# Flamingo gated block on 8 cores: 72 warm-up matmuls in four places, and the gates spread by a matmul

### What does this kernel compute?

```python
def attend(x, w1, w2):                      # both weights are ctx_1024, [32, 256, 512]
    h = einsum('eth,efh->etf', x, w1)
    return einsum('etf,efh->eth', gelu(h, approximate=True), w2)

def ffn(x, w_fc, b_fc, w_proj, b_proj):     # hidden width 2048
    h = einsum('bsk,nk->bsn', block_quant(x), block_quant(w_fc)) + b_fc
    h = gelu(h, approximate=False)
    return einsum('bsk,nk->bsn', block_quant(h), block_quant(w_proj)) + b_proj

x = x + tanh(g_xattn[0]) * attend(layernorm(x), ctx_1024, ctx_1024)
x = x + tanh(g_ffn[0]) * ffn(layernorm(x), w_fc, b_fc, w_proj, b_proj)
```

### Which lines change?

TensorE now runs 20 warm-up matmuls, a matmul that spreads the two gates to 128 partitions of PSUM, and 36 more warm-up matmuls ahead of the first turn, and 8 behind each of the first two turns. The gates come by two DMAs of one value each into one partition. ScalarE takes their Tanh from PSUM. VectorE sets a row of ones first. All else keeps its order.

```diff
@@ -36,7 +36,7 @@
 LN1_OF = {m: n for n, tiles in enumerate(LN1) for m in tiles}
 RING = 2
 FC_RING = 4
-WARM = 48
+WARM = (20, 36, 8)
 
 PROJ_CUTS = HT.bit_length() - 1
 FC_CUTS = BLK.bit_length() - 1
@@ -78,7 +78,8 @@
         eye = sb("eye", [P, P], F32)
         eye16 = sb("eye16", [P, P], BF16)
         minus16 = sb("minus16", [P, P], BF16)
-        gates = sb("gates", [P, 2], F32)
+        ones = sb("ones", [1, P], F32)
+        gates = sb("gates", [1, 2], F32)
         gate = sb("gate", [P, 2], F32)
         fc_bias = sb("fc_bias", [P, HT], F32)
         proj_bias = sb("proj_bias", [P, D], F32)
...
-        eye_zero, eye_ready, eye16_ready, minus_ready, power_ready, gate_ready, rows_zero, rows_ready, part_done, rest_done = (
-            sem(n) for n in ("eye_zero", "eye_ready", "eye16_ready", "minus_ready", "power_ready", "gate_ready", "rows_zero",
+        eye_zero, eye_ready, eye16_ready, minus_ready, power_ready, ones_ready, gate_spread, gate_ready, rows_zero, rows_ready, part_done, rest_done = (
+            sem(n) for n in ("eye_zero", "eye_ready", "eye16_ready", "minus_ready", "power_ready", "ones_ready", "gate_spread", "gate_ready", "rows_zero",
                              "rows_ready", "part_done", "rest_done"))
         bn1_done, mv1_done, eps1_done, rstd1_ready, stat1_ready, xn_vector, xn_scalar = (
             sem(n) for n in ("bn1_done", "mv1_done", "eps1_done", "rstd1_ready", "stat1_ready", "xn_vector", "xn_scalar"))
@@ -412,11 +413,23 @@
                         if last:
                             mm.then_inc(y_ready, 1)
 
+            def warm(count):
+                for _ in range(count):
+                    pe.matmul(ps_o[:, 0, :P], eye16[:], eye16[:], start=True, stop=True)
+
+            def spread_gates():
+                pe.wait_ge(ones_ready, 1)
+                pe.wait_ge(gate_in, 32)
+                pe.matmul(ps_h[:, 1, :2], ones[:], gates[:], start=True, stop=True).then_inc(gate_spread, 1)
+
             pe.wait_ge(eye16_ready, 1)
-            for _ in range(WARM):
-                pe.matmul(ps_o[:, 0, :P], eye16[:], eye16[:], start=True, stop=True)
+            warm(WARM[0])
+            spread_gates()
+            warm(WARM[1])
             turn("xn", 0)
+            warm(WARM[2])
             turn("xn", 1)
+            warm(WARM[2])
             scores(0)
             turn("xn", 2)
             turn("xn", 3)
@@ -532,7 +545,7 @@
 
             def load_gelu():
                 act.wait_ge(spare_done, 2)
-                nc.scalar.activation(spare[:], gates[:, :1], ACT.Gelu).then_inc(spare_done, 1)
+                nc.scalar.activation(spare[:], power[:, :1], ACT.Gelu).then_inc(spare_done, 1)
 
             def magnitudes(g, n):
 
@@ -559,13 +572,13 @@
                 nc.scalar.activation(projT[:, :, DC * c:DC * (c + 1)], upper(proj_raw[c]), ACT.Abs).then_inc(pabs_ready, 1)
 
             for j, g in enumerate((g_xattn, g_ffn)):
-                act.dma_start(gates[:, j:j + 1], g.partition_broadcast(P)).then_inc(gate_in, 16)
+                act.dma_start(gates[:, j:j + 1], g.unsqueeze(0)).then_inc(gate_in, 16)
             act.wait_ge(power_ready, 1)
             nc.scalar.activation(spare[:], power[:, :1], ACT.Tanh).then_inc(spare_done, 1)
-            act.wait_ge(gate_in, 32)
-            nc.scalar.activation(gate[:], gates[:], ACT.Tanh).then_inc(gate_ready, 1)
+            act.wait_ge(gate_spread, 1)
+            nc.scalar.activation(gate[:], ps_h[:, 1, :2], ACT.Tanh).then_inc(gate_ready, 1)
             act.wait_ge(spare_done, 1)
-            nc.scalar.activation(spare[:], gates[:, :1], ACT.Gelu_apprx_tanh).then_inc(spare_done, 1)
+            nc.scalar.activation(spare[:], power[:, :1], ACT.Gelu_apprx_tanh).then_inc(spare_done, 1)
             copy("xn", 0)
             copy("xn", 1)
             gelu1(0)
@@ -900,6 +913,7 @@
                     nc.vector.scalar_tensor_tensor(x[:, m, at], result_bank(m, at), gate[:, 1:2], x[:, m, at],
                                                    ALU.mult, ALU.add).then_inc(y_vector, 1)
 
+            nc.vector.memset(ones[:], 1.0).then_inc(ones_ready, 1)
             nc.vector.memset(add_rows[:], 0.0).then_inc(rows_zero, 1)
             dve.wait_ge(rows_zero, 1)
             for row in BIAS_ROWS:
```

### What does the profiler show before the change?

How to read it: one execution, slowest core, us unless ns; L and a number is a source line. 1 busy time by engine, 2 the same in 40 slices (tenths; PEclk the granted TensorE clock), 3 DMA queues, 4 the chain that set the end, 5 groups by cost and what they waited for, 6 DMA issues and landing times.

```text
span 130.7 us, 1995 instructions; the slowest of 8 cores (127.7 to 130.7 us)
## 1 busy us (share of the span) xinstructions
PE 119.7 (92%) x745; PEld 77.0 (59%) x745; DVE 109.1 (84%) x188; ACT 81.7 (62%) x112; POOL 19.3 (15%) x42
## 2 busy tenths in 40 slices
PE   3936999999999999999999997799999999999970
PEld 3924887657888777557677665444444444455530
DVE  2151952897999989999999999999999999999972
ACT  4053048889895999899999999499999300000000
POOL 2050370021300005599200000000000000000000
PEclk9995589999999999999999999999999999999998
DMA  2499899999999997000000000000000000800016
GB/s 38 89 402 259 279 256 350 326 287 369 359 332 321 350 363 205 8 0 5 0 0 0 5 0 0 0 0 5 0 0 0 0 3 1 320 5 0 0 68 253
DMA packets 5481, 17.17 MB, mean 131 GB/s; under 512 B 992, under 2 KB 1248, under 8 KB 4576
## 3 DMA queue, kind: packets, MB, share of 16 engines
q1 hardware_dynamic: 5184, 17.05, 39.9%
q10 hardware_dynamic: 288, 0.00, 0.1%
HBM read 14.95 MB, written 2.10 MB: 130 GB/s over the span
## 4 chain that ended last, share of the span: by engine, by line
PE 58%; DVE 24%; ACT 6%; DMA 5%; issue 3%; POOL 1%; DVEq 1%; SPq 0%; ACTq 0%
PE ps_h L353 13%; PE ps_o L364 11%; PE ps_o L410 8%; DVE hq L882 8%; PE ps_h L382 8%; PE ps_t L340 7%; DMA x<-x_dram 5%; DVE x L900 4%; PE ps_t L342 3%; PE ps_t L341 3%; DVE hq L889 3%; PE ps_t L326 3%; ACT habs L546 2%; ACT hid L530 2%; DVE hmax L842 2%
## 5 line engine op out<-in xcount | busy, mean ns | idle before, releaser
L410 PE MATMUL ps_o<-projT,hq 128*128 128x512 bf16 (+1 forms) x128 | 27.5, 366 | 0.0
L382 PE MATMUL ps_h<-xqT,fcT 128*128 128x512 bf16 x96 | 23.2, 379 | 0.7 <-ACT xqT L503 0.7
L410 PEld LDWEIGHTS ps_o<-projT,hq 128*128 128x128 bf16 x128 | 12.5, 98 | 13.0
L882 DVE TENSOR_TENSOR hq<-hid,hinv 128x1024 int16<-128x1024 f32 (+2 forms) x14 | 19.2, 1370 | 0.1
L353 PE MATMUL ps_h<-norm,ctx 128*128 128x256 f32 x64 | 17.1, 428 | 0.7 <-ACT norm L503 0.7
L546 ACT ACTIVATE habs<-hid 128x1024 bf16<-128x1024 bf16 x16 | 16.9, 1076 | 0.4
L530 ACT ACTIVATE hid<-ps_h,fc_bias 128x512 f32<-128x512 f32 x24 | 15.9, 694 | 1.4 <-PE ps_h L382 1.3
L353 PEld LDWEIGHTS ps_h<-norm,ctx 128*128 128x128 f32 x64 | 13.7, 218 | 3.7 <-ACT norm L503 1.1
L364 PE MATMUL ps_o<-ctx,act 128*128 128x512 f32 x32 | 15.2, 602 | 0.0
L340 PE MATMUL ps_t<-eye,fc_raw 128*128 128x128 f32 x64 | 15.1, 278 | 0.0
L382 PEld LDWEIGHTS ps_h<-xqT,fcT 128*128 128x128 bf16 x96 | 8.9, 98 | 10.2 <-ACT xqT L503 0.8
(11 more groups left out here) (88 smaller groups left out, 198.0 us busy)
## 6 DMA issues: line engine op xcount, KB each, us to landing
fc_raw<-w_fc_dram SPq DMA_DIRECT2D x3, 1024.0 KB, 27.8
x<-x_dram SPq DMA_DIRECT2D x8, 256.0 KB, 8.4
ctx<-cols_dram SPq DMA_DIRECT2D x4, 512.0 KB, 16.9
ctx<-rows_dram SPq DMA_DIRECT2D x4, 512.0 KB, 20.5
proj_front<-w_proj_dram SPq DMA_DIRECT2D x2, 1024.0 KB, 23.2
proj_tail<-w_proj_dram SPq DMA_DIRECT2D x2, 1024.0 KB, 27.4
out_dram<-x SPq DMA_DIRECT2D x7, 256.0 KB, 2.0
fc_raw<-w_fc_dram SPq DMA_DIRECT2D x2, 512.0 KB, 15.2
```

The lines of the kernel that those rows point to most:

```text
L382: mm = pe.matmul(hidden_bank(g, t), fcT[:, k, t * P:(t + 1) * P], xqT[:, k, TOK * g:TOK * (g + 1)], start=(k == 0), stop=(k == KT - 1))
L410: mm = pe.matmul(result_bank(GT * g + m, at), hq[g][:, t, m * P:(m + 1) * P], projT[:, t, at], start=False, stop=(last and t == tiles[-1]))
L882: nc.vector.tensor_tensor(hq[g][:, at, :].bitcast(I16), hid[g][:, at, :], hinv[:].unsqueeze(1).broadcast_to([P, at.stop - at.start, TOK]), ...
```

### How long did it take before?

| | before |
|---|---|
| time, median of 3 runs | 132.8 us (132.49 to 132.93) |
| the profiled execution's own time | 132.87 us |
| its span on the slowest core, 5 | 130.7 us |
| TensorE matmul busy | 119.7 us (92%) |
| VectorE busy | 109.1 us (84%) |
| ScalarE busy | 81.7 us (62%) |

### What was predicted before the run?

TensorE, with its granted clock, was taken to bound the opening. Core 5's savings of 0.5 and 2.6 us would start its third turn 1.7 us earlier, gaining 1.2 there and about 1.0 for the run: 131.8 us, range 130.7 to 132.9.

### Faster or slower?

New time over old: 0.9957, so close to no change.

The changed kernel takes 132.7 us in the median of all its 20 executions (132.95 us before). The ratio is 0.9957 of the time before, 95% interval 0.9939 to 0.9975, so it is faster by 0.43%, about 0.57 us; I had forecast 1.0 us. The median of the twelve executions that the ratio uses is 132.4 us.

What follows compares the result with a forecast made beforehand.

Steps and rivals of the forecast that it cites:

- The warm-ups, and the eight fillers behind each turn, keep the clock on most cores: TensorE's opening: 56 warm-ups, then eight more covering 0.4 to 0.6 us of each turn's gap, hold the clock.
- 56 warm-ups at 107 ns each end near 8.1 us: TensorE ahead of the first turn: 56 warm-ups fill the idle time after 7.1 us, ending near 8.1.
- The slowest core saves 3.1 us in the second turn and the first scores, and its third turn starts 1.7 us earlier, at 16.4: TensorE, core 5: second turn saves 0.5 us, scores 2.6; third turn waits for its normalised tile, starting near 16.4.
- So that core gains 1.2 us, at 0.7 us of span per us of third turn, and the run 1.0: Whole span: about 0.7 to one from the cores' spread; core 5 gains 1.2 us, the run about 1.0.
- The gates cost little, as their Tanh is ahead of nothing critical: Gate loads: Tanh waited until 7.76 us ahead of nothing critical; two single values should land by 4.1 us.
- the late gates: Rival, ahead of the remaining 36 warm-ups: TensorE stalls, first turns 0.5 us later, clock not saved, 133.3 us; slower 0.11.

### Why was the prediction right in its mechanism and wrong in its size?

The main cause of the measured gain is TensorE's clock in the opening. Before, 149 of 208 cores (26 executions of eight) had a mean granted clock of 0.987 or less. In the profiled execution the five such cores took 5.1 to 6.2 us for the first scores, mostly at 1.2 GHz, and the others 3.7. With the 72 warm-up matmuls alone, the gates loaded as before, it was 9 of 96 cores, and the kernel took 132.16 us, ratio 0.9944 (0.9925 to 0.9963): no less than the gain of 0.43% of the whole change. That the held clock acts by the earlier third turn is shown by delaying this turn: with the same warm-ups and 80 matmuls ahead of it, a core with the full clock throughout and its third turn at 18.12 us ended at 130.9 us, as the slowest core before (18.07 and 130.7). The mean of the longest core's span fell by 0.8 us, from 130.93 to 130.13.

- *The warm-ups, and the eight fillers behind each turn, keep the clock on most cores*: right. With the warm-ups alone TensorE's pauses behind the first two turns were 0.2 us, and the first scores took 3.7 us. The Trainium skill, page "TensorE: Matmul & The Clock Gate", Part 1, says of the gate that "the default state is throttled, and activity releases the throttle"; the traces agree, as the first scores took 5.4 us again on a core of the changed kernel that had idled 2.45 us for its context. The length of a pause does not decide it alone: with the first weight slice loaded ahead of the second context, two cores waited 3.3 and 3.4 us for that context and then ran the scores in 3.69 us, at the full clock.
- *56 warm-ups at 107 ns each end near 8.1 us*: roughly right, 7.4 to 8.6 us with the whole change, as the last ones run faster (36 in 2.8 us on core 5).
- *The slowest core saves 3.1 us in the second turn and the first scores, and its third turn starts 1.7 us earlier, at 16.4*: the saving was right (1.12 to 0.66 us, and 6.18 to 3.72, on the same core with the warm-ups alone). The start moved by more than forecast, to 15.1 with the warm-ups alone and to 14.0 with the whole change. The forecast let it wait for a normalised tile pair made from 15.82 us on; with the warm-ups alone that pair was made from 14.45 us.
- *So that core gains 1.2 us, at 0.7 us of span per us of third turn, and the run 1.0*: this is the step that failed. The rate was read from eight cores of one execution, in which the cores with late third turns were also those whose x tiles and weights landed late: the four latest began the first turn at 8.8 to 9.0 us and took the first weight slice at 21.2 to 21.6, the four others at 7.6 to 7.9 and 18.8 to 20.2. So part of the spread was the loads', which no warm-up moved. A core's clock did not sort the spans either: core 4, which dropped, took 128.3 us, core 1, which did not, 129.2. And the chain of work that ended last passed through the first scores on three cores only (0, 4 and 5), through a weight load on the rest.

  What the runs showed in place of the rate is free time and then the full cost. With the warm-ups alone, a third turn 2.96 us earlier on the same core gave 0.5 us at the end, where the rate of 0.7 would have given 2.1, and ScalarE waited 3.56 us for the first weight slice where it had waited 0.32. Delaying the third turn of the changed kernel by 40 matmuls, which moved it back by about 1.9 us, cost nothing that was seen, ratio 0.9956 (0.9931 to 0.9982) against 0.9957. Delaying it by 80 behind the warm-ups alone cost 3.4 us (135.55 us, ratio 1.0179 against 0.9944), and there each core's first rounding of the hidden values followed its third turn by 67.1 to 67.6 us, as on the slowest core before. The end follows whichever is later: TensorE's order of work or the loads, with 1.1 to 2.5 us between them on the slower cores when the clock holds. The start at 18.07 lay behind the loads by only about the 0.5 us that this core gained; the longest core gained 0.8 in the mean. The two misses pulled opposite ways, the start moving by more and the end by less than forecast, so the forecast was nearer to the result than its rate was.
- *The gates cost little, as their Tanh is ahead of nothing critical*: near. They landed in time: the spreading matmul ran at 4.3 us, with no stall ahead of the next 36, so the late gates that the forecast named as its main risk did not come about. That their old form held up the x tiles was not foreseen. Their new form lets the first x tile be used at 3.4 to 4.1 us instead of 4.9 to 6.1, and the end is not seen to profit, as the first scores then wait for their context on six of eight cores. With the gates alone changed the ratio was 0.9977 (0.9946 to 1.0008), and that run doesn't tell a small gain from none.
- What stays open is whether the gates cost something. The whole change and the warm-ups alone overlap in their intervals (0.9957 and 0.9944). The longest core differs by 0.2 us (130.34 and 130.13), but the mean core is 129.67 us with the whole change and 129.05 with the warm-ups alone, and before it was 129.42. So the whole change shortens the longest core and lengthens the mean one. With the gates as single values all eight cores end closer together (1.38 us apart in the mean, against 2.55 with the warm-ups alone). Whether they then get in each other's way was not tested.

Loading the first weight slice ahead of the second batch's context, with the same 72 warm-ups and the old gates, took 136.34 us, 4.2 us more than without the exchange: TensorE then waited 2.7 to 3.4 us for that context on seven cores, and four cores ran its scores at 1.2 GHz. So more than one load binds here.

### What carries over to other kernels?

A clock that is held on TensorE is worth what the next limit leaves: before summing up the time of the faster matmuls, look at what the engines behind them will wait for, here a weight slice that core 5 took at 21.6 us before, at 20.2 with the change and at 21.8 with the warm-ups alone, whatever TensorE did. A rate read across cores of one execution mixes everything in which those cores differ; delaying the step in question by a known amount, twice, gives the free time and the rate behind it. Following the last work back on each core, not on the slowest alone, would have told before any run that the step bound three cores of eight. Where a chain ends on whichever core is last, take the longest core over many executions, as a change can help the late cores and leave or harm the mean.

### What did the runs show of the hardware?

- Two DMAs that repeat one value of 4 bytes to 128 partitions held up the large loads beside them. In a span that moves 17.17 MB they are the 288 packets of their queue, which has 4 after the change, with 0.1% of the engines' time:

```profile
q10 hardware_dynamic: 288, 0.00, 0.1%
```

```profile
q10 hardware_dynamic: 4, 0.00, 0.0%
```

  Yet without them the first x tile was there at 3.4 to 4.1 us instead of 4.9 to 6.1 on the eight cores, 0.9 to 2.7 us earlier core by core. It was so too with the gates alone changed (3.4 to 3.9 us), and not with the warm-ups alone (5.0 to 5.9). The price stood at the head of the loads, where the share of busy time does not show it.
- The granted clock in the windows does not show the start: it reads 1.00 from 2.0 to 7.1 us on core 5 of the kernel before, while 48 matmuls of 128 columns took 5.15 us there, 107 ns each, which for 128 columns is the pace of 1.2 GHz:

```profile
2.00:7.10 5.10, 5.10 (x48) 4.95 (x48) 0.92 (x3) 1.14 (x2) 0.04 (x1) 1.00 0.56 122
```

- Pauses of the same length ended either way. With the weight slice loaded first, a wait of 3.33 us for the context was followed by 1.2 GHz in the scores on core 0 (5.38 us) and by the full clock on core 1 (3.69 us). Before the change, core 4 had no pause over 0.67 us between its warm-ups and the first scores, which took 5.41 us; core 6 had the same pauses within 0.11 us and took 3.72.
